# Two tiles share the first pass over W1 and W2: half passes of the FFN at the start of an eight-core adaLN block

## What was changed

Tiles 0 and 1 take their FFN together, in two halves of the 4096 hidden values: W1 parts 0 to 7 of tile 0, then of tile 1; then two passes (`pe_sub`) over W2, each of four slots, for 512 output columns each and both tiles; then the same with parts 8 to 15. A W2 slot now holds 512 hidden rows by 512 columns, so the host lays W2 out anew, and every later tile uses the slots in that form. After each pass `v_sub` adds the gated partial sum into x. Gelu's output of the pair goes to `hid` and to the space of V and of two scratch tiles, so V is loaded later and its norms are taken on ScalarE (squares) and VectorE (root). wmod has six staging buffers instead of eight, so that the first two W1 blocks need not wait for one. Tile 1's first part begins in the setup; tile 2, in `pe_third`, takes tile 3's through TensorE's transposes.

```diff
-    wm_st = [w1f[:, (r + 2) % 8, :] for r in range(8)]
+    wm_st = [w1f[:, (r + 4) % 8, :] for r in range(6)]
+    w2v = w2r.ap().rearrange("p s a (b d) -> p s (a b) d", b=2)
+    hid_of = [[hid[:, w % 2, :, :] for w in range(4)], [vgh[:, 0], vgh[:, 1], rsh, hlh]]
...
+    def pe_pair(pe):
+        pe_lat(pe, 1)
+        pe_h2(pe, 0, 2)
+        pe_pw1(pe, 0, 0)
...
+        pe_pw1(pe, 0, 7)
+        pe_conv(pe, 1, 1)
+        pe_prep_router(pe)
+        pe_prep_mean(pe)
+        pe_prep_usq(pe)
         pe.wait_ge(S["gate_gb"], 1)
+        pe.wait_ge(S["row_c"], 5)
+        pe.wait_ge(S["h1_c"], 3)
         pe_bcast(pe, 5, 4)
+        pe_h2(pe, 1, 0)
+        for p in range(4):
+            pe_pw1(pe, 1, p)
+        pe_h1(pe, 2, 0)
         for p in range(4, 8):
+            pe_pw1(pe, 1, p)
+        pe_sub(pe, 0)
+        pe_route(pe, 0, 0)
+        pe_route(pe, 0, 1)
+        pe_sub(pe, 1)
+        pe_route(pe, 1, 0)
+        pe_route(pe, 1, 1)
+        pe_lat(pe, 2)
...
+        for p in range(12, 16):
+            pe_pw1(pe, 1, p)
+        pe_sub(pe, 2)
+        pe_dynh(pe, 0)
+        pe_sub(pe, 3)
+        pe_route(pe, 2, 0)
+        pe_route(pe, 2, 1)
...
+    def pe_sub_slot(pe, j, i, tiles):
+        k, w = 4 * j + i, 2 * (j // 2) + i // 2
+        pe.wait_ge(S[f"w2c{k % 4}"], 16 * (k // 4 + 1))
+        for c in range(4):
+            for tile in tiles:
+                for g in range(2):
+                    mm = pe.matmul(bS[tile][g], hid_of[tile][w][:, 4 * (i % 2) + c, 128 * g:128 * (g + 1)], w2v[:, k % 4, c, :], ...)
...
+    def v_sub(v, j):
+        cols = slice(512 * (j % 2), 512 * (j % 2) + 512)
+        for tile in range(2):
+            for g in range(2):
+                x, u = xs[:, slot(tile, g), cols], tmp[:, 512 * g:512 * (g + 1)]
...
+                v.tensor_tensor(u, bS[tile][g], bcg[:, 1, cols], ALU.mult).then_inc(...)
+                v.drain()
+                op = v.tensor_tensor(x, x, u, ALU.add)
...
     def v_pair(v):
+        v_bits(v, 1)
+        v_syn(v, 1)
+        v_corr(v, 1)
+        v_x2(v, 1, 0)
+        v_x2(v, 1, 1)
+        v_prep_router(v)
+        v_h2k(v, 1)
+        v_h2stats(v, 1)
+        v_gate(v, 5, "gate_gb")
+        v_prep_mean(v)
+        v_prep_unorm(v)
+        v_norm1(v, 2)
+        v_prep_scale(v)
+        v_uv(v, 2)
...
     # setup, VectorE
         v_corr(v, 0)
+        v_xnorm(v, 1, 3)
         v_x2(v, 0, 0)
         v_x2(v, 0, 1)
-        v_h2(v, 0)
+        v_uv(v, 1)
+        v_h2k(v, 0)
+        v_h2stats(v, 0)
...
     # GpSimd, loads
+        for s in range(4):
+            w2_cast_load(pool, s)
+        x_load(pool, 2)
+        w1_load(pool, 4)
+        w1_load(pool, 5)
+        for s in range(4, 8):
+            w2_cast_load(pool, s)
+        w1_load(pool, 6)
+        w1_load(pool, 7)
...
+        pool.wait_ge(S["w2_free"], 8)
         pool.dma_start(out=vg.ap().rearrange("p k d -> p (k d)"), in_=vh[:]).then_inc(S["v_d"], 16)
+        for s in range(8, 16):
+            w2_cast_load(pool, s)
```

More of the change, by code:

```diff
@@ L179, in build_nc @@
     bout = [[psap[:, 4, :], psap[:, 5, :]], [psap[:, 6, :], psap[:, 7, :]]]
-    tpb = [psap[:, g, :].bitcast(BF16).rearrange("p (a b) -> p a b", a=8) for g in range(4)]
+    bS = [[psap[:, 4 + 2 * tile + g, :] for g in range(2)] for tile in range(2)]
+    junk = psap[:, 6, :]
+    zt1 = zk.ap().rearrange("p a b -> p (a b)").rearrange("p (c t) -> p c t", c=4)
+    ztp = [zt.ap(), zt1]
+    tpb = [psap[:, g, :].bitcast(BF16).rearrange("p (a b) -> p a b", a=8) for g in range(8)]
     pFULL = psap[:, 0, 0:T]
@@ L217, in sync_program @@
         row_store(sp, 3, 5, "gate_gb", 1, "rows_e")
[L218 to L223, removed]
-            else:
[L225 to L228, removed]
+        for s in range(12):
+            w2_store(sp, s)
+        h2_store(sp, 2, 0)
+        h2_load(sp, 2, 0)
+        for s in range(12, 16):
+            w2_store(sp, s)
+        h2_store(sp, 2, 1)
+        h2_load(sp, 2, 1)
+        for k in range(16, 20):
+            w2_load(sp, k)
+        for t in range(2, NT):
+            n, m, k = t + 1, t + 2, 16 * (t - 1)
+            z_store(sp, t)
+            for l in range(4, 8):
+                w2_load(sp, k + l)
+            z_load(sp, t)
+            if t == 2:
+                for l in range(8, 12):
+                    w2_load(sp, k + l)
+                h2_store(sp, n, 0)
+                w2_load(sp, k + 12)
+                h2_load(sp, n, 0)
+                w2_load(sp, k + 13)
+                h2_store(sp, n, 1)
+                w2_load(sp, k + 14)
+                h2_load(sp, n, 1)
+                w2_load(sp, k + 15)
+                h1_store(sp, m, 0)
+                h1_store(sp, m, 1)
+                h1_load(sp, m)
+            else:
                 if n < NT:
@@ L392, in w1_load, with w2_cast_load @@
     def w1_load(pool, q):
-        pool.wait_ge(S["wm_used"], 17 + q)
+        if q >= 2:
+            pool.wait_ge(S["wm_used"], 17 + q)
         pool.dma_start(out=w1t[:, (q + 2) % 8, :, :].rearrange("p c j -> p (c j)"), in_=w1h[q]).then_inc(S[f"w1_d{q}"], 16)
[L396 to L400, removed]
+    def w2_cast_load(pool, s):
+        if s >= 4:
+            pool.wait_ge(S["w2_free"], s - 3)
+            pool.wait_ge(S[f"w2s{s % 4}"], 16 * (s // 4))
+        pool.dma_start(out=w2r[:, s % 4, :, :].rearrange("p a b -> p (a b)"), in_=w2h[w2_row(s)]).then_inc(S[f"w2c{s % 4}"], 16)
     def tensor_program(pe):
         pe_setup(pe)
-        pe_first(pe)
-        for t in range(1, NT):
+        pe_pair(pe)
+        for t in range(2, NT):
             n = t + 1
             nxt = n < NT
[L409 to L428, removed]
+            if t == 2:
+                pe_third(pe)
+            else:
+                if nxt:
+                    pe_lat(pe, n)
+                pe_w1(pe, t, 0)
+                pe_w1(pe, t, 1)
+                if nxt:
+                    pe_syn(pe, n)
+                pe_w1(pe, t, 2)
+                pe_w1(pe, t, 3)
+                if nxt:
+                    pe_ws(pe, n)
+                for p in range(4, 8):
+                    pe_w1(pe, t, p)
+                if nxt:
+                    pe_conv(pe, n, 0)
+                pe_w2(pe, t, 0)
+                if nxt:
+                    pe_conv(pe, n, 1)
+                for p in range(8, 12):
+                    pe_w1(pe, t, p)
+                pe_w2(pe, t, 1)
             for p in range(12, 16 if nxt else 14):
@@ L442, in tensor_program, with pe_third @@
                 pe_last(pe, t)
-    def pe_first(pe):
+    def pe_third(pe):
         for p in range(4):
-            pe_w1(pe, 0, p)
+            pe_w1(pe, 2, p)
+        pe_h1(pe, 3, 0)
+        for p in range(4, 8):
+            pe_w1(pe, 2, p)
+        pe_w2(pe, 2, 0)
+        pe_lat(pe, 3)
+        pe_w1(pe, 2, 8)
+        pe_syn(pe, 3)
+        pe_w1(pe, 2, 9)
+        pe_ws(pe, 3)
+        pe_w1(pe, 2, 10)
+        pe_w1(pe, 2, 11)
+        pe_conv(pe, 3, 0)
+        pe_w2(pe, 2, 1)
+        pe_conv(pe, 3, 1)
@@ new lines, in pe_pair @@
+        pe_route(pe, 1, 1)
+        pe_lat(pe, 2)
+        pe_pw1(pe, 0, 8)
+        pe_pw1(pe, 0, 9)
+        pe_zt(pe, 0)
+        pe_syn(pe, 2)
+        pe_pw1(pe, 0, 10)
+        pe_pw1(pe, 0, 11)
+        pe_ws(pe, 2)
+        for p in range(12, 16):
+            pe_pw1(pe, 0, p)
+        pe_conv(pe, 2, 0)
+        for p in range(8, 12):
+            pe_pw1(pe, 1, p)
+        pe_zt(pe, 1)
+        pe_conv(pe, 2, 1)
+        for p in range(12, 16):
+            pe_pw1(pe, 1, p)
+        pe_sub(pe, 2)
@@ new lines, in pe_pair, with pw1_no, pe_pw1 @@
+        pe_dynh(pe, 0)
+        pe_sub(pe, 3)
+        pe_route(pe, 2, 0)
+        pe_route(pe, 2, 1)
+    def pw1_no(tile, p):
+        return 16 * (p // 8) + 8 * tile + p % 8
+    def pe_pw1(pe, tile, p):
+        m = pw1_no(tile, p)
+        if p % 2 == 0:
+            pe.wait_ge(S[f"w1_d{p // 2}"], 16)
+        if m < 2:
+            pe.wait_ge(S["h2t_c"], 2)
+        else:
+            pe.wait_ge(S["gelu"], m - 1)
+        if m == 8:
+            pe.wait_ge(S["h2t_c"], 4)
+        if m == 16:
+            pe.wait_ge(S["clip_c"], 4)
+        if m == 17:
+            pe.wait_ge(S["hl_c"], 4)
+        grp = (p // 2 + 2) % 8
+        for j in range(2):
+            o = 256 * (p % 2) + 128 * j
+            for c in range(8):
+                mm = pe.matmul(psap[:, 2 + p % 2, T * j:T * (j + 1)], w1t[:, grp, c, o:o + 128], h2t[:, tile, c, :],
+                               start=(c == 0), stop=(c == 7))
+        mm.then_inc(S["w1_mm"], 1)
@@ new lines, in pe_sub @@
+    def pe_sub(pe, j):
+        half, h = j // 2, j % 2
+        pe.wait_ge(S["gelu"], 16 * (half + 1))
+        if j == 0:
+            pe.wait_ge(S["bc_c"], 8)
+            pe.wait_ge(S["un_v"], 1)
+            pe.wait_ge(S["mean_c"], 1)
+        if j == 2:
+            pe.wait_ge(S["vsq"], 8)
+            pe.wait_ge(S["zt_c"], 2)
+        if j == 3:
+            for tile in range(2):
```

(239 more changed lines are left out.)

311 lines of the change are left out of this document (133 added, 178 removed).

## The computation

```python
mod = (silu(c) @ wmod).reshape(16, 6, 1, 1024)      # sa, ca, ga, sb, cb, gb
h = layernorm(x) * (1 + ca) + sa
x1 = ifft(fft(h) * filt).real                       # filt from x[0, 0]'s fractal dimension
bits = (sigmoid(x1 @ W_el + b_el) > 0.5)
x = x + ga * (x1 + golay_correct(bits) @ W_le + b_le)
h = layernorm(x) * (1 + cb) + sb
alpha = softplus(clip(layernorm(h) @ router_W.T + router_b, -10, 10))      # 512 routes
phi, idx = top_k(alpha, 8); S = sum(phi); Z = phi / (S + eps) * tanh(S)
dyn = ((h . unit(U)[idx]) * Z) @ unit(V)[idx] * gamma
x = x + gb * (gelu(h @ W1.T) @ W2.T + dyn)          # W1 4096 x 1024, W2 1024 x 4096
```

## Baseline

| | |
|---|---|
| time, median of 3 (lowest to highest) | 1314.33 us (1313.97 to 1316.09) |
| the profiled execution: its own time / span of its slowest core | 1315.46 us / 1314.4 us |
| TensorE busy | 1215.0 us, 92% |
| VectorE busy | 913.1 us, 69% |
| ScalarE busy | 353.7 us, 27% |
| chain that ended last | TensorE 78%, VectorE 8%, DMA 7% |
| DMA moved | 254.06 MB, 193 GB/s on average |

### Profiler output for the unedited kernel

One profiled execution on the slowest core, in us unless ns is written; L12 is line 12 of the kernel. 1 busy time (PEld: TensorE's weight loads), 2 busy tenths in 40 slices (PEclk: granted clock), 3 DMA queues, 4 the chain that ended last, 5 costly groups with the idle time before them and its releaser, 6 DMA issues.

```text
span 1314.4 us, 23199 instructions; the slowest of 8 cores (1301.6 to 1314.4 us)
## 1 busy us (share of the span) xinstructions
PE 1215.0 (92%) x7898; PEld 754.5 (57%) x7981; DVE 913.1 (69%) x2028; ACT 353.7 (27%) x535; POOL 50.5 (4%) x98
## 2 busy tenths in 40 slices
PE   3645978899999999999999999999999999999998
PEld 0212724475756666666656575756666665657574
DVE  4616458687777868687777777787868787777431
ACT  1212331523222232323232322223232323232320
POOL 1001101000000000000000000000000000000000
PEclk9656978999999999999999999999999999999999
DMA  9999998657565666656677747666655665573634
GB/s 292 343 267 167 199 199 200 170 168 219 167 196 176 178 191 184 197 169 200 188 206 207 213 153 219 190 187 187 177 180 168 205 188 185 171 215 124 202 128 156
DMA packets 116550, 254.06 MB, mean 193 GB/s; under 512 B 29155, under 2 KB 61047, under 8 KB 111954
## 3 DMA queue, kind: packets, MB, share of 16 engines
q1 hardware_dynamic: 102128, 198.83, 50.1%
q0 software_dynamic: 13248, 53.16, 17.1%
q10 hardware_dynamic: 1058, 0.58, 0.3%
HBM read 229.12 MB, written 43.33 MB: 207 GB/s over the span
## 4 chain that ended last, share of the span: by engine, by line
PE 78%; DVE 8%; DMA 7%; DVEq 3%; issue 2%; ACT 1%; SPq 0%; another core or an unknown queue 0%; ACTq 0%
PE ps L720 31%; PE ps L740 27%; PE ps L694 4%; DMA w1t<-wmod 4%; PE ps L697 3%; PE ps L770 3%; PE ps L665 2%; DMA h2k<-ext_scr 1%; PE ps L635 1%; PE ps L661 1%; DMA h1t<-xt_scr 1%; DVE st L862 1%; DVE tmp L952 1%; DMA ext_scr<-zt 1%; DVE xs L954 1%
## 5 line engine op out<-in xcount | busy, mean ns | idle before, releaser
L720 PE MATMUL ps<-h2t,w1t 128*128 128x256 bf16 x4096 | 459.8, 273 | 1.3 <-ACT h2t L1328 1.3
L740 PE MATMUL ps<-w2r,hid 128*128 128x512 bf16 x1968 | 441.9, 380 | 8.5 <-DMA w2r<-W2T 6.0
L720 PEld LDWEIGHTS ps<-h2t,w1t 128*128 128x128 bf16 x4096 | 401.3, 98 | 56.3 <-issue 2.3
L740 PEld LDWEIGHTS ps<-w2r,hid 128*128 128x128 bf16 x2016 | 197.1, 98 | 239.1 <-issue 10.3
L1461 ACT ACTIVATE hid<-ps 128x512 bf16<-128x512 f32 x256 | 152.9, 597 | 409.9 <-PE ps L720 409.9
L600 PE MATMUL ps<-w1t,sil 128*4 128x256 f32 x384 | 38.7, 551 | 32.7 <-DMA w1t<-wmod 32.5
L694 PE MATMUL ps<-wgc,h2t 128*128 128x512 bf16 x254 | 61.7, 386 | 5.7 <-DVE rsb L1014 3.4
L910 DVE TENSOR_SCALAR h1t<-h1t,sacol 128x256 bf16<-128x256 bf16 x128 | 34.4, 342 | 43.2 <-DMA h1t<-xt_scr 29.8
L697 PE MATMUL ps<-ut,h2t 128*128 128x512 bf16 x255 | 61.5, 384 | 0.1
L862 DVE BATCH_NORM_STATS2 st<-xs 128x6 f32<-128x512 f32 x72 | 44.5, 681 | 19.1 <-DMA xs<-x 16.0
L1443 ACT ACTIVATE hls<-ps 128x512 f32<-128x512 f32 x32 | 19.1, 597 | 139.9 <-PE ps L697 136.4
(11 more groups left out here) (254 smaller groups left out, 1161.3 us busy)
## 6 DMA issues: line engine op xcount, KB each, us to landing
w2r<-w2bf_scr SPq DMA_DIRECT2D x240, 512.0 KB, 5.3
w1t<-wmod SPq DMA_DIRECT2D x24, 1024.0 KB, 25.5
xs<-x POOLq DMA_DIRECT2D x32, 512.0 KB, 5.5
out<-xs POOLq DMA_DIRECT2D x30, 512.0 KB, 3.1
w1t<-W1T POOLq DMA_DIRECT2D x8, 1024.0 KB, 22.0
w2r<-W2T POOLq DMA_DIRECT2D x16, 512.0 KB, 17.7
w2bf_scr<-w2r SPq DMA_DIRECT2D x16, 512.0 KB, 9.1
ht_scr<-h2k SPq DMA_DIRECT2D x28, 256.0 KB, 2.2
```

The lines of the kernel that those rows point to most:

```text
L720: mm = pe.matmul(psap[:, 2 + p % 2, T * j:T * (j + 1)], w1t[:, grp, c, o:o + 128], h2t[:, t % 2, c, :], start=(c == 0), stop=(c == 7))
L740: mm = pe.matmul(bout[g][h], hid[:, w % 2, 2 * i + j, 128 * g:128 * (g + 1)], w2r[:, k % 4, j, 512 * h:512 * (h + 1)], start=(w == 0 and i ...
```

## Expected

The prediction took full DMA engines up to 240 us to leave TensorE unfed in the warm-up; 21 + 6 - 5 - 8 - 9 = 5 us gained gave 1309 us, range 1293 to 1322 us.

## On the chip

New time over old: 1.030, so slower.

The changed kernel is slower. Three executions took 1353.71 to 1354.67 us, with a median of 1354.41 us, against 1314.33 us for the kernel before (the median of three, 1313.97 to 1316.09 us). The ratio is 1.030, with a 95% interval of 1.0277 to 1.0324: about 40 us more. Two further executions, 1374.63 and 1451.32 us, aren't used here, since one die ran at a lowered clock in them. The profiled execution took 1354.67 us, with a span of 1353.6 us on its slowest core.

The account below looks back on a forecast made before the run.

Parts of the forecast that it names:

- 21 us of idle time in four windows: First FFN stretch, tiles 0 and 1: waits for W1, router and W2 bytes should go, at best 21 us gained.
- The clock: First FFN stretch: matmuls no longer run at a lowered granted clock, an estimated 6 us gained.
- The later start: Before the FFN: VectorE builds tile 1's latent input ahead of tile 0's second normalization, 5 us lost.
- The waits between the two first halves: Between the two tiles' first W1 halves: TensorE waits for tile 1's normalization and piece 5's gate, about 8 us lost.
- The remaining waits: Clips, store and reload of tile 3's x, and the last four W2 blocks: 9 us lost together.
- no loss in later tiles: Tiles behind the pair keep their pace, since their order hardly changes; no term in the sum.
- The rival that was named: W2 sub-passes: VectorE, adding four partial sums per tile, paces the pair; 15 us more waits, about 1324 us; slower 0.26.

## Review

### Why the prediction was wrong

Forecast were 1309 us, 5 us less than before, in a range of 1293 to 1322 us. Measured are 1354.4 us, 40 us more. The cause that the experiments show is this: taking the two tiles together freed TensorE from DMA, but moved more work of VectorE and ScalarE onto TensorE's path, in an order that made TensorE wait. In the stretch from the first FFN matmul to tile 4's latents its idle time rose from 23.4 to 51.5 us. Three changes of order on those two engines, with all matmuls and transfers kept, brought the kernel from 1354.4 to 1328.6 us: 26 of the 40 us.

**What TensorE was waiting for in the kernel before.** The prediction took all 21 us of idle time in four windows as waits for bytes that the pair would remove, as the DMA engines were full. TensorE's own waits in that kernel, from the FFN's start to 329 us, say otherwise (the five largest of them):

```profile
PE ps L740 <- DMA w2r<-W2T: 6.0, 5, 2.2
PE ps L611 <- DMA wgc<-RWT: 6.0, 1, 6.0
PE ps L479 <- ACT h1t L1322: 3.6, 1, 3.6
PE ps L694 <- DVE rsb L1014: 3.4, 1, 3.4
PE ps L694 <- ACT h2t L1328: 2.0, 1, 2.0
```

Only 12.0 of the 22.9 us of waits in this stretch were for DMA, and 11.3 us of the 21 in the four windows. In the last of the windows the DMA share was only 0.52 and the wait, 3.6 us, was for ScalarE. The change did remove most of the DMA waits: 2.7 us, for W2, are left, so 9.3 us were gained. The mechanism was right and its term too large by 12 us. A full DMA engine tells that bytes are moved, not that TensorE waits for them.

**The clock.** Forecast were 6 us back from matmuls at a lowered clock. TensorE's clock has levels at 1.2 and 2.4 GHz, and the profile gives the granted share of the upper one. After each new gap it was low again: 0.76 from 160 to 200 us (0.69 and 0.93 in these windows before), 0.75 from 340 to 360 us, and 0.89 from 420 to 440 us. The 64 W1 matmuls after the gate took 9.4 us, where 64 at full clock take 7.15. Busy time grew by 8.3 us instead of shrinking by 6. This term had its sign from the belief that the gaps would close.

**The later start.** Forecast were 5 us lost, as VectorE prepares tile 1's input ahead of tile 0's second normalization. The FFN started at 131.1 us, against 130.5: hardly anything was lost on balance. The pass itself cost about what was forecast, 4.6 us on VectorE from 112.6 to 117.1 us. But the residual of tile 0's second half began at 107.8 us instead of 111.9. In the kernel before, two broadcasts of modulation rows stood on the chain: 1.9 us of float32 matmuls from 95.9 us, ahead of the code's syndromes (`pe_syn`), and 3.7 us from 104.0 us, between the two filter halves. In the setup of the changed kernel each comes one place later, the first between the halves, beside VectorE's residual, the second behind them. That move was in the change and missing from the sum. That it brought the whole 4.2 us is argued from the chains: no run has it alone, and some of the filter's matmuls also ran faster there (0.60 against 1.01 us for four).

**The waits between the two first halves.** Forecast were 8 us, at tile 1's normalization and the gate. Measured were 9.0 us at the gate, behind tile 1's normalization on VectorE (159 to 173 us), and 3.2 us before it, at the router's preparation. With the gate moved into VectorE's free time the kernel took 1344 to 1348 us, 6 to 10 us less. The place was right and the size 4 us too small.

**The remaining waits: the step that failed worst.** Forecast were 9 us for the clips, the reload of tile 3's x and the last W2 blocks together, and no loss in later tiles. The waits named below add up to 27.7 us. Three things were missed or undersized.

- V's preparation wasn't in the sum at all. ScalarE did eight squares in one block of 0.8 us each while its Gelus and the filter's copy stood behind them; then VectorE took V's roots and scaled V, 4.9 us, with the residual of tile 2 behind it. TensorE waited 2.8 and 4.7 us. Spread out, with the residual first, the kernel took 1343.3 us: 11 us.
- Tile 3's normalization waited 4.3 us for x, until 345.3 us, and then worked for 7.1 us. The prediction named the reload, but not where it would reach TensorE. It missed that tile 2's top-8 stood behind this normalization on VectorE, ScalarE's Tanh waited for the top-8, and tile 2's Gelus waited behind the Tanh: TensorE, which needs nothing of tile 3 there, was idle for 10.2 us. With the top-8 first the kernel took 1347.4 us: 7 us.
- Tile 2's own FFN was taken to run at its old pace. It lost 10 us in waits (6.2 for the transposed h, 3.8 for tile 4's latent input). The likely reason is that tile 3's first part began inside it, not ahead of it; with x left out and that part moved ahead, about 5 us were gained (below).

The first two are the same thing: on one engine, instructions that wait or take long hold up what stands behind them in the program. The Trainium skill, in "PSUM — Partial Sum Buffer", section "Engine vs sequencer instructions", states that the queues of ScalarE, VectorE and GpSimdE are strict FIFO. The trace agrees: nothing passed the waiting normalization on VectorE (4.3 us), nor the waiting Tanh on ScalarE (8.1 us).

**The terms together**, as measured, in us: 9.3 gained from DMA waits, 8.3 lost in slower matmuls, 0.7 in the later start, 12.2 between the two first halves, and 27.7 in the remaining waits. The smaller waits shrank a little, from 11.8 to 9.2, and the tiles behind cost 2. That comes to about 40 us.

**The rival that was named** had the right sign: VectorE paces the pair, with 15 us more of waits at the half passes over W2, at 1324 us. Its place was wrong. No wait of TensorE for the adds after a half pass shows in the trace; VectorE held up TensorE at the gate, the preparation and the top-8.

**Beside the orders.** With the three changes of order in, leaving out tile 3's load of x gained nothing clear of noise (1327.0 against 1328.6 us). Leaving it out and also starting tile 3's first part ahead of tile 2's W1 parts gave 1321.9 us. So some 5 of the last 14 us hang on tile 3's first part having no lead over tile 2's FFN. Having it back takes the order; whether it also takes the early x is open, as the order alone, with the load kept, wasn't run. The last 7 us over the kernel before are open. The traces show where they lie: from the first FFN matmul to tile 4's latents the median over the eight cores was 268.7 us before, 303.8 in the changed kernel, 278.1 with the three changes of order and 274.2 in the run that took 1321.9 us, while the rest of the kernel took 912.6 us before and 912.4 in that run. Which wait inside the stretch makes them isn't shown.

### What to carry to other kernels

Before a gain from fewer or later transfers is booked, read what TensorE waits for, and book only the waits that name a DMA; here that was about half, 12.0 of 22.9 us. When two units of work are merged, write down for VectorE and ScalarE which instruction can wait longest, and what stands behind it in the queue that the matmuls need next: one normalization of a later tile, with 4.3 us of waiting for its load and 7.1 us of work, cost TensorE 10.2 us by way of a Tanh. Merging tiles can also take away the lead with which the next tile's first part was done, so the tile behind the merged ones must be costed anew.

### What the runs showed of the hardware

Gaps cost twice. The idle time from the first FFN matmul to tile 4's latents rose by 28.1 us, and TensorE's busy time for nearly the same matmuls by another 8.3 us, at a lower mean granted clock (0.90 against 0.93, and 0.95 against 1.00).

ScalarE's square with a sum over 512 columns took 0.60 us and 0.19 us to read the sum out, 0.80 us from one start to the next; eight make 6.4 us. One table load took 1.28 us, and the routing of each tile has two.
